# Sums over four key tiles with the fourth added by VectorE, and a first norm inside attention

### What is the reference?

```python
h = _layernorm(x) * (1 + ca) + sa
mixed = (transposed h) @ Wqkv.T            # q, k, v of 16 heads of 32
attn = softmax(q @ k.T / sqrt(32))
out = (attn @ v) @ Wproj.T + bproj
x = x + ga * out
h = _layernorm(x) * (1 + cb) + sb
shared = silu(h @ Wsg) * (h @ Wsu) @ Wsd * sigmoid(h @ Wse)
x = x + gb * (shared + top-4 expert outputs)
```

### What was edited?

The key tiles of a unit form two sets of four. GpSimd adds the second and the third tile of a set, VectorE the fourth (`last_add`), and `sums` multiplies acc twice in a unit, after the first transposed score tile of steps 6 and 2. The last unit has one set of four and two of two. At the end of attention the last weighted sums stand ahead of `first_blocks`, each pair of row tiles gets its last block ahead of the next pair, and the residual and the norm of the first two row tiles move from the next block into attention, with the first shared weights' load and split. The split parts of the second pair's context lie in the buffers of the query and key weights.

```diff
@@ -159,11 +160,6 @@
         keep("res", [P, HALF // P, D])
         after.close()
 
-    with ExitStack() as over:
-        take(over, "ahead_of_h2", [P, 2 * KT * D + 3 * 2 * KT * P + 2 * D])
-        take(over, "c1_h", [P, 2, KT, P], F32R)
-        take(over, "c1_l", [P, 2, KT, P], F32R)
-
     with ExitStack() as experts:
         for n in range(2):
             take(experts, f"e_gu{n}", [P, 2, 2, KT, F])
...
@@ -592,10 +588,14 @@
     GROUPS = 2 * CC
 
 
-    SETS = [(0, 1), (2, 3), (4, 5), (6, 7)]
-    SUMS_AT = (3, 5, 7, 9)
-    ADDED = [kt for tiles in SETS for kt in tiles[1:]]
+    SETS = [(0, 1, 2, 3), (4, 5, 6, 7)]
+    LAST_SETS = [(0, 1, 2, 3), (4, 5), (6, 7)]
+    ADDED = [kt for tiles in SETS for kt in tiles[1:3]]
     ADDS = len(ADDED)
+    VEC_ADDED = [tiles[3] for tiles in SETS]
+    VEC_ADD_AT = [(kt + 1) % QT for kt in VEC_ADDED]
+    SUMS_AT = (6, QT + 2)
+    ALL_SUMS = len(SETS) * (PAIRS - 1) + len(LAST_SETS)
     NORM_AFTER = 6
 
     UNITS = [(hd, qt) for qt in range(QT) for hd in range(2)]
...
@@ -716,11 +717,14 @@
...
-        ck1, c1_h, c1_l = late["ck1"], late["c1_h"], late["c1_l"]
+        ck1, c1_h, c1_l = late["ck1"], wqk_h, wqk_l
...
@@ -738,6 +742,9 @@
 
             tiles = next(tiles for tiles in SETS if kt in tiles)
             return ADDS * u + ADDED.index(max(kt, tiles[1])) + 1
+
+        def vec_adds_to(u, n):
+            return len(SETS) * u + n + 1
 
         def bank(what):
             return (ps_s + ps_t)[bank_no[what]][:]
...
@@ -851,6 +858,8 @@
                         eng.dma_start(ct[:, r, 0:KT - 1], ctx_v[:, 0:KT - 1, (2 + r) * P:(3 + r) * P])\
                             .then_inc(s_ct[r], 16)
             store_ctx(PAIRS - 2)
+            eng.wait_ge(s_st, TILES * (PAIRS - 1))
+            eng.dma_start(late["ws_raw"][:, 0], wsh[0]).then_inc(s_wsl, 16)
             eng.wait_ge(s_wp, 16)
             eng.wait_ge(s_ga, 16 * B)
             eng.wait_ge(s_bp, 16)
...
@@ -898,10 +907,15 @@
                 for kt in range(QT):
                     if kt == 1 and u + 4 < PAIRS:
                         split_w(u + 4)
-                    if kt in ADDED and not (u == PAIRS - 1 and kt in SETS[-1]):
+                    if kt in ADDED and not (u == PAIRS - 1 and kt in LAST_SETS[-1]):
                         add(u, kt)
                     if kt == NORM_AFTER and u >= 1:
                         norm(u - 1)
+            eng.wait_ge(s_proj, 2 * PAIRS)
+            eng.memset(late["mhalf2"][:], -0.5).then_inc(s_init, 1)
+            eng.wait_ge(s_init, SLOTS3 + 1)
+            eng.wait_ge(s_stat2, 5)
+            eng.tensor_tensor(late["rstd2"][:], late["veps2"][:], late["mhalf2"][:], ALU.pow).then_inc(s_rstd2, 1)
 
         @block.tensor
         def _(eng):
...
@@ -965,14 +979,18 @@
                 mm.then_inc(s_pv, 1)
 
             def sums(u, n):
-                final = n == len(SETS) - 1
+                sets = LAST_SETS if u == PAIRS - 1 else SETS
+                final = n == len(sets) - 1
                 if n == 0:
                     ge(eng, s_os, u)
                 if u == PAIRS - 1 and final:
-                    sources = [probs[:, (QT * u + kt) % RING] for kt in SETS[n]]
+                    sources = [probs[:, (QT * u + kt) % RING] for kt in sets[n]]
                 else:
                     for hd in range(2):
-                        eng.wait_ge(s_add[hd], adds_to(u, SETS[n][-1]))
+                        if sets[n][-1] in VEC_ADDED:
+                            eng.wait_ge(s_vadd[hd], vec_adds_to(u, n))
+                        else:
+                            eng.wait_ge(s_add[hd], adds_to(u, sets[n][-1]))
                     sources = [acc]
                 for k, src in enumerate(sources):
                     for g in range(GROUPS):
...
@@ -1000,6 +1018,10 @@
                     pre, post = scores_at(u, kt)
                     for n in range(2 * CC):
                         scores_t(u, kt, n)
+                        if n == 0 and kt == SUMS_AT[0]:
+                            sums(u, 0)
+                        if n == 0 and kt == SUMS_AT[1] - QT and u >= 1:
+                            sums(u - 1, 1)
                         if n < len(pre):
                             score(*pre[n])
                     if u == 0 and kt == 0:
...
@@ -1010,11 +1032,8 @@
                         weighted(u, kt - 1)
                     elif u >= 1:
                         weighted(u - 1, QT - 1)
-                    for n, step in enumerate(SUMS_AT):
-                        if step == kt:
-                            sums(u, n)
-                        elif step == kt + QT and u >= 1:
-                            sums(u - 1, n)
+                    if u == PAIRS - 1 and kt == QT - 1:
+                        sums(u, 1)
                     for w, m in post:
                         score(w, m)
                     if kt == ROW_AT and u + 1 < PAIRS:
...
@@ -1036,19 +1055,19 @@
             eng.wait_ge(s_pre, 2)
             eng.wait_ge(s_fold, 3 * KT + 2 + KT)
             eng.wait_ge(s_bias, 8)
+            weighted(PAIRS - 1, QT - 1)
+            sums(PAIRS - 1, len(LAST_SETS) - 1)
             for r in range(2):
                 first_blocks(r)
-            weighted(PAIRS - 1, QT - 1)
-            for n, step in enumerate(SUMS_AT):
-                if step >= QT:
-                    sums(PAIRS - 1, n)
+            eng.wait_ge(s_ctl, 2)
+            for r in range(2):
+                last_block(r)
             eng.wait_ge(s_pre, 3)
             for r in range(2, 4):
                 first_blocks(r)
-            for i in range(2):
-                eng.wait_ge(s_ctl, 2 * (i + 1))
-                for r in range(2 * i, 2 * i + 2):
-                    last_block(r)
+            eng.wait_ge(s_ctl, 4)
+            for r in range(2, 4):
+                last_block(r)
 
         @block.scalar
         def _(eng):
...
@@ -1079,15 +1098,18 @@
                     for n in range(2 * CC):
                         hd, cc = n // CC, n % CC
                         if old >= 0 and cc == 0:
-                            eng.wait_ge(s_add[hd], adds_to(old // QT, old % QT))
+                            if old % QT in VEC_ADDED:
+                                eng.wait_ge(s_vadd[hd], vec_adds_to(old // QT, VEC_ADDED.index(old % QT)))
+                            else:
+                                eng.wait_ge(s_add[hd], adds_to(old // QT, old % QT))
                         tile = 2 * CC * kt + n
                         eng.wait_ge(s_st, TILES * u + tile + 1)
                         eng.activation(probs[:, (QT * u + kt) % RING, hd, cc * HALF:(cc + 1) * HALF],
                                        ps_t[tile % BANKS][:], ACT.Exp, scale=SCALE).then_inc(s_ex, 1)
+                        if n == 1 and kt == SUMS_AT[-1] - QT and u >= 1:
+                            copy_sums(u - 1)
                     if kt == 0 and u >= 1:
                         copy_context(u - 1)
-                    if kt == SUMS_AT[-1] - QT and u >= 1:
-                        copy_sums(u - 1)
                     if u == 0 and kt == 0:
                         high_part(2, 1)
                     if kt in PROJ_AT and u + 3 < PAIRS:
...
@@ -1108,6 +1130,8 @@
             eng.wait_ge(s_c14, 2)
             eng.wait_ge(s_c15, 2)
             eng.activation(c1_h[:, :, KT - 1], ck1[:], ACT.Copy).then_inc(s_cth, 2)
+            eng.wait_ge(s_wsl, 16)
+            eng.activation(late["ws_h"][:, 0], late["ws_raw"][:, 0], ACT.Copy).then_inc(s_wsh, 1)
 
         @block.vector
         def _(eng):
...
@@ -1142,6 +1166,13 @@
                 eng.wait_ge(s_mt, u + 1)
                 ge(eng, s_mr, 32 * u)
                 eng.tensor_copy(mrow[:], bank(("M", u, 0))[0:4 * QT, 0:P]).then_inc(s_used, 1)
+
+            def last_add(u, n, hd):
+                kt = VEC_ADDED[n]
+                eng.wait_ge(s_ex, exps_done(u, kt, CC * (hd + 1)))
+                eng.wait_ge(s_add[hd], adds_to(u, SETS[n][2]))
+                eng.tensor_tensor(acc[:, hd, :], acc[:, hd, :], probs[:, (QT * u + kt) % RING, hd, :], ALU.add)\
+                    .then_inc(s_vadd[hd], 1)
 
             def inverse(u):
                 eng.wait_ge(s_sr, 16 * (u + 1))
...
@@ -1219,9 +1250,16 @@
                         maximum(w, m)
                         if m == TILES - 1:
                             pack_maxima(w)
+                    set_done = [(w, n) for w, n in ((u, 0), (u - 1, 1)) if kt == VEC_ADD_AT[n] and w >= 0]
+                    for w, n in set_done:
+                        last_add(w, n, 0)
+                    if u == PAIRS - 1:
+                        for w, n in set_done:
+                            last_add(w, n, 1)
+                        set_done = []
                     if u == PAIRS - 1 and kt == 0:
                         fold()
-                    if kt == 4 and u >= 1:
+                    if kt == 5 and u >= 1:
                         inverse(u - 1)
                     if u == PAIRS - 1 and kt == 5:
```

(98 more changed lines are left out.)

4 lines of the change are left out of this document (1 added, 3 removed).

### What does the profiler show before the change?

How to read it: one execution, slowest core, us unless ns; L and a number is a source line. 1 busy time by engine, 2 the same in 40 slices (tenths; PEclk the granted TensorE clock), 3 DMA queues, 4 the chain that set the end, 5 groups by cost and what they waited for, 6 DMA issues and landing times. The chain is left out here.

```text
span 1271.8 us, 17343 instructions
## 1 busy us (share of the span) xinstructions
PE 1216.0 (96%) x6120; PEld 758.5 (60%) x6120; DVE 744.0 (58%) x1371; ACT 537.8 (42%) x919; POOL 568.7 (45%) x429
## 2 busy tenths in 40 slices
PE   6997999999999999999996999989999999999897
PEld 3775555455555555554345888776566556668776
DVE  6637666666666666667756877762222132225988
ACT  3521555555555555556643554422222122222342
POOL 1132566666666666657741344462111111108770
PEclk8997999999999999999996999999999999999999
DMA  7622322333333322223315673509998789845550
GB/s 281 232 59 68 76 59 69 75 76 77 73 71 76 77 70 68 56 50 88 92 51 169 212 256 109 207 11 354 349 329 325 285 315 401 341 160 189 183 191 34
DMA packets 75837, 199.18 MB, mean 157 GB/s; under 512 B 22726, under 2 KB 31302, under 8 KB 70888
## 3 DMA queue, kind: packets, MB, share of 16 engines
q1 hardware_dynamic: 55928, 112.82, 29.1%
q0 software_dynamic: 19824, 85.26, 18.8%
HBM read 156.56 MB, written 41.16 MB: 155 GB/s over the span
## 5 line engine op out<-in xcount | busy, mean ns | idle before, releaser
L883 POOL TENSOR_TENSOR acc<-probs 128x1024 f32<-128x1024 f32 x126 | 298.5, 2389 | 186.8 <-PE ps_o L980 186.0
L1127 DVE TENSOR_REDUCE mx<-ps_s 128x1 f32<-128x512 f32 x496 | 308.7, 684 | 94.7 <-PE ps_s L930 93.2
L1085 ACT ACTIVATE probs<-ps_t 128x512 f32<-128x512 f32 x512 | 271.3, 599 | 153.2 <-PE ps_t L950 136.4
L930 PE MATMUL ps_s<-stack 96*128 96x512 f32 x496 | 207.3, 432 | 6.4 <-DVE part L1118 5.1
L950 PE MATMUL ps_t<-stack 98*128 98x512 f32 x512 | 208.0, 417 | 3.9 <-ACT probs L1085 3.0
L930 PEld LDWEIGHTS ps_s<-stack 96*128 96x128 f32 x496 | 92.8, 192 | 94.2 <-DVE mx L1127 52.4
L950 PEld LDWEIGHTS ps_t<-stack 98*128 98x128 f32 x512 | 96.9, 191 | 71.5 <-ACT probs L1085 41.6
L961 PE MATMUL ps_o<-probs,v_all 128*32 128x512 f32 x1024 | 136.4, 605 | 0.0
L2205 DVE TENSOR_TENSOR gu<-sil,ps_up 128x512 f32<-128x512 f32 x44 | 30.2, 685 | 129.2 <-PE ps_up L1718 109.1
L1594 POOL DMA_INDIRECT xe_d<-h,slot_i x64 | 72.0, 1125 | 60.4 <-DVE slot_i L2041 43.0
L1912 ACT ACTIVATE gu_h<-gu 128x512 fp32r<-128x512 f32 x44 | 27.8, 631 | 150.8 <-DVE gu L2205 150.8
(11 more groups left out here) (294 smaller groups left out, 1964.3 us busy)
## 6 DMA issues: line engine op xcount, KB each, us to landing
e_gu<-in_wgu POOLq DMA_DIRECT2D x15, 2816.0 KB, 10.5
ws_raw<-in_wsh SPq DMA_DIRECT2D x35, 768.0 KB, 5.8
stack<-part SPq DMA_DIRECT2D x176, 128.0 KB, 2.3
e_da<-in_wd_a POOLq DMA_DIRECT2D x16, 1024.0 KB, 6.8
e_db<-in_wd_b POOLq DMA_DIRECT2D x16, 384.0 KB, 8.4
x_sb<-in_x SPq DMA_DIRECT2D x16, 256.0 KB, 4.4
wm<-in_wmod SPq DMA_DIRECT2D x4, 1024.0 KB, 6.8
xe_d<-zero SPq DMA_DIRECT2D x16, 256.0 KB, 9.2
```

The source lines that it names most:

```text
L883: eng.tensor_tensor(acc[:, hd, :], old, new, ALU.add).then_inc(s_add[hd], 1)
L930: eng.matmul(bank(what), stack[u % SLOTS3][0:STACK, hd, qt * P:(qt + 1) * P], stack[u % SLOTS3][0:STACK, 2 + hd, cc * HALF:(cc + 1) * HALF ...
L1085: eng.activation(probs[:, (QT * u + kt) % RING, hd, cc * HALF:(cc + 1) * HALF], ps_t[tile % BANKS][:], ACT.Exp, scale=SCALE).then_inc(s_ex, 1)
L1127: eng.tensor_reduce(mx[:, u % 2, at, cc:cc + 1], bank(("S", u, m)), AX.X, ALU.max)\
```

### What were the times without the change?

| | us |
|---|---|
| median of three runs | 1267.03 |
| lowest and highest | 1264.28 and 1269.23 |
| the profiled execution | 1273.57 |
| its span | 1271.8 |
| PE busy | 1216.0 (96%) |
| DVE busy | 744.0 (58%) |
| POOL busy | 568.7 (45%) |
| ACT busy | 537.8 (42%) |

### Faster or slower?

The edit cost 3.7% of the run time.

The changed kernel takes 1315.63 us in the median of four runs (1306.28 to 1321.29), the kernel before 1267.79 us on the same chips. The ratio is 1.037, with a 95% interval of 1.034 to 1.0399: 48 us slower. The profiled execution of the changed kernel is the longest of its four.

A forecast was written before the change was run, and what follows sets the result against it. TensorE, busiest inside attention, was taken to set the pace, with VectorE close behind. From 1267 us, 2 us for attention and 7 us for the stage change came off and 2 us lost came on: 1260 us, between 1243 and 1271.

The forecast's parts named there:

- Two groups of ones-products fewer save 1.94 us per pair: TensorE in attention: four groups of 0.97 us per pair become two; 29 us over 15 pairs, 30 us at most.
- An addition takes 1.17 us, and the second set's two give back about 2.1 us per pair: VectorE in the two steps with most scores: fourth score waits about 2.1 us; about 2 us per pair given back.
- The first set's additions fall into time that VectorE has free: Attention: the first set's two additions per pair fall where VectorE waits for a projection or has banks in hand.
- The clock: TensorE's granted clock in attention: the prediction has no term for it.
- Additions beside GpSimd's, 1 us of stall in each pair, 1275 us: Rival: VectorE's additions nearly twice as long beside GpSimd's in attention; 15 us in all, 1275 us; chance of slower 0.11.
- The tail gives 7 us: Behind attention: weighted sums about 4 us earlier, residual and norm during projections, first gate product about 7 us earlier.
- The last pair's fold behind an addition, about 2 us: Last pair: weight fold behind an addition waiting for GpSimd, first set's last addition behind the fold; about 2 us lost.
- the 2 us gained in attention: Attention as a whole: saved ones-products less what VectorE's additions give back; keeps 0 to 8 us, taken as 2 us.

### Why was the prediction wrong?

Main cause: the additions that the change gives to VectorE, above all those of the second set of key tiles. These come at the end of step 0 and in step 1 of a pair of heads. In these two of its eight steps TensorE makes six and then five score tiles, whose maxima VectorE takes with hardly any idle time, and TensorE waits out 1.9 us of the 2.4 us that the additions take. With the 30 additions of this set cut from 1024 to 8 columns the kernel took 1271.9 us in place of 1315.6; with all 62 cut, 1257.0 us. In the twelve pairs 1 to 12, where a pair took 34.5 us before and takes 33.4 us with all 62 cut (401.1 us for the twelve), the changed kernel takes 448.3 us. These 47 us have three parts, of which the forecast time held the first alone:

- **VectorE's own time: 22 us.** With GpSimd's additions cut to 8 columns, so that no addition of VectorE is held up, step 1 of a pair took 5.62 us at full clock; with VectorE's additions cut instead it took 3.74 us. That is 1.9 us per pair, 22 us in twelve.
- **TensorE's clock: 14 to 18 us.** It fell to 1.2 GHz for 37.5 us of these pairs. With seven repeated products per pair laid into the gaps it stayed at 2.4 GHz, and the twelve pairs took 434.1 us against 448.3, 14 us less with more work. The upper figure comes from the pairs of the changed kernel itself: at full clock a pair takes 36.2 us with the meeting named below and 35.3 us without it, and the eight pairs in which the clock fell exceed these by 18 us together. The four runs of the changed kernel point the same way: the shortest, 1306.3 us, had a mean granted clock of 0.967, the longest, 1321.3 us, 0.954.
- **Meetings with GpSimd: 7 to 11 us.** A VectorE operation on 16 columns started right behind an addition of GpSimd in seven of these pairs and took 2.4 us in place of 0.17. With the repeated products, where the clock was full throughout, the nine pairs with this meeting took 36.2 to 37.0 us and the three without it 35.2 to 35.5 us, so it costs about 1 us where it comes, 7 us in seven pairs. The upper figure is what is left of 434.1 us after 401.1 and 22.4, and that kernel had nine such pairs. VectorE's own additions of up to 2.2 us, held up by GpSimd, stand in the pairs of 35.2 us as well and cost next to nothing there. The two ranges go together: clock and meetings are 25 us in all.

The steps of the prediction, one by one:

- **"Two groups of ones-products fewer save 1.94 us per pair": mis-sized; 1.1 us measured** (34.5 to 33.4 us with VectorE's additions short). Leaving a group away in steps 1, 3, 5 and 7 saved 0.8 to 0.9 us each. The two that stay were moved in between two score products, and there they lengthened their steps by 1.2 us (step 2, 2.73 to 3.93) and 1.1 us (step 6, 2.74 to 3.84).
- **"An addition takes 1.17 us, and the second set's two give back about 2.1 us per pair": right** as far as it went (1.21 us, and 1.9 us per pair). But with a saving of 1.1 us this alone makes a pair 0.8 us slower, 35.3 against 34.5 (with GpSimd's additions short, at full clock), where I had taken attention as 0 to 8 us faster.
- **"The first set's additions fall into time that VectorE has free", a term of nothing: missed.** With the second set's additions short, the first set's 32 made the kernel 15 us slower (1271.9 against 1257.0 us): 8 us in pairs 1 to 12, where seven pairs then have the 16-column operation behind GpSimd's addition, and 12 us in the last three, with some gained back behind them.
- **The clock: a term left out, that is, put at nothing.** The trace before shows 1.00 in pairs 1 to 15 with less than 1 us of idle TensorE in twelve of them, and I took the clock as given. With gaps of 0.5 to 1.0 and of 1.0 us within one step it fell in eight of twelve pairs. The Trainium skill (TensorE: Matmul & The Clock Gate, Part 1) says that the clock has two levels, 1.2 and 2.4 GHz, set by how busy TensorE has been of late. The trace agrees: groups of weighted sums take 1.06 us at the one level and up to 1.94 us at the other, and the change comes behind the gaps. What the lower level costs has to be priced with every gap that a change opens.
- **"Additions beside GpSimd's, 1 us of stall in each pair, 1275 us" was the rival I named.** VectorE's additions did take up to 2.2 us beside GpSimd's, but it was the small operation on 16 columns whose wait cost TensorE time, about 1 us in seven of twelve pairs, and that came on top of the other parts. So the size per pair was near by luck. The 1275 us of this rival also lay outside the range of 1243 to 1271 that I gave.
- **"The tail gives 7 us": right.** Without the sums over four key tiles it made the kernel 6.4 us faster (1262.8 against 1269.2 us), and the way from the last transposed product to the first gate product fell from 37.3 to 27.3 us in that kernel.
- **"The last pair's fold behind an addition, about 2 us": too small.** The last three pairs took 104.4 us against 79.6. In the last one, step 6 took 8.2 us against 2.7, as the first set's last additions stand behind the fold on VectorE; they started at 696.57, right behind its last operation, and TensorE was idle for 2.4 us until they had ended. The mean clock over these pairs was 0.84. Even with all of VectorE's additions short they took 85.6 us. With GpSimd's additions short and VectorE's whole they took 87.1 us, so most of the loss there needs both engines' additions: two of VectorE's took 3.1 and 3.3 us. How the 19 us between 104.4 and 85.6 split among the waits, the clock and the meetings was not measured one by one.

So the sum of the prediction was wrong by the 2 us gained in attention, where 34 us were lost in pairs 1 to 12, and by the 2 us lost at its end, where the last three pairs lost 25; the tail behind attention came out as forecast.

### What carries over to other kernels?

An engine that is idle for a third of its time (VectorE here, busy for 258.6 of 400 us inside attention) can still have none to give where the work would land: look at the step in which the added work comes, how many banks lie between the two engines there, and place it where that engine waits. A gap of TensorE can cost more than its length, since the clock may fall behind it, so a change that takes work from TensorE and opens gaps can lose twice. And before work is split between VectorE and GpSimd, look for VectorE operations with two inputs in SBUF, however small, that may now start beside a long one of GpSimd.

### What did the runs show that was not expected?

- With gaps of 0.5 to 1.0 and of 1.0 us in one step the granted clock fell in eight of twelve pairs, and with like gaps it did not in the other four. With GpSimd's additions short the two gaps were 0.7 and 1.0 us in all twelve pairs, and the clock fell in five. What tells these apart stays open.
- Products repeated into the same bank made the kernel faster: 98 more products, 11 us less between the medians.
- A group of products with the column of ones costs 0.8 to 0.9 us behind the weighted sums, and 1.1 to 1.2 us between two score products.
- An operation on 16 columns took 2.4 us in place of 0.17 where it started right behind an addition of GpSimd.
